# Main attention: reciprocals of the denominators spread by four transfers, and the denominators' transfers moved between the stack loads

## The chip, the cores and the metric

The kernel runs on one core of one Trainium2 chip. The metric is the device time of one execution in microseconds (us). The program is one launch with many stages (linear attention, a mixture of experts, a norm, a second mixture, and the attention layer); only one of the two last stages, the main attention, is changed.

## The reference

The main attention takes four sequences of 1024 tokens with 256 features, in 16 heads of 16. The scores are scaled by a factor for each query and head, and the result is the plain softmax average plus a bias, of which 0.3 goes into the sum with two other attentions:

```python
q = (hidden_states @ Wq + bq).reshape(b, s, NH, HD).transpose(0, 2, 1, 3)
k = (hidden_states @ Wk + bk).reshape(b, s, NH, HD).transpose(0, 2, 1, 3)
v = (hidden_states @ Wv + bv).reshape(b, s, NH, HD).transpose(0, 2, 1, 3)
scores = jnp.einsum('bhqd,bhkd->bhqk', q, k) / jnp.sqrt(jnp.asarray(HD, q.dtype))
mod = jax.nn.sigmoid(hidden_states @ cg_W + cg_b + (cons_vec @ am_W + am_b))
scores = scores * mod.transpose(0, 2, 1)[..., None]
probs = jax.nn.softmax(scores, axis=-1)
ctx = jnp.einsum('bhqk,bhkd->bhqd', probs, v).transpose(0, 2, 1, 3).reshape(b, s, h)
...
ctx = ctx * (1.0 - CAUSAL_W) + causal_ctx * CAUSAL_W
```

## The kernel before

**Tiling.** The function `main_attention` works on one sequence after the other (four "turns": the first and the last written out, the two between in a loop). A turn has four groups `g` of four heads, and a group eight steps `t`, one for each 128 keys. In a step TensorE makes four score tiles of 128x1024 (keys by queries; q and k are held as stacks of six bf16 products, `q_stack` and `k_stack`), ScalarE takes their exponentials into `probs`, and TensorE weighs the values with them into `acc` (`weigh`, one step later). A head's 16 rows of `acc` are followed by a 17th that sums the exponentials: rows 32 j + 16 hold the softmax denominators of the group's four heads.

**Tests.** The maximum of each row of scores must be known before the exponentials. So beside each step TensorE also makes eight score tiles of 128x512 for heads further on (kind "max") into two PSUM banks by turns, and VectorE reduces each (L2020). The maxima of a group for steps 0 to 5 are those of the next group, from step 6 on of the group after that; at step 6 of a group the next group's maxima are joined, transposed (kind "rows") and brought as two bf16 rows into `q_stack` through DRAM by the sync queue (`maxima_rows`, L1742). `Main.tests_at` writes down the order of tests for each step, and TensorE and VectorE follow the same list.

**Denominators.** In step 1 of the next group VectorE copies `acc` to `context` (L2012). The sync queue stores rows 16, 48, 80 and 112 of it to DRAM (L1749) and loads them as 128x32 into `den` (L1751); in step 3 VectorE takes the reciprocals (L2016); the sync queue stores them (L1753) and loads four rows into `rden` (L1756). At the end of step 5 two more tests (kind "den") multiply `rden` with `pick`, a 128x128 matrix of zeros and ones, so that each head's reciprocals stand on its 32 partitions in a PSUM bank (L1852); VectorE multiplies each bank with `context` and 0.3 (L2034), drains, and adds the bias (L2037). `store_result` sends the group's 4 heads to DRAM (L1764).

**Sync queue.** All transfers of the stage are issued by the sync queue in the order that its program has them; it waits where an instruction of it waits. At the start of a turn it waits until all exponentials of the turn before are done, issues the next sequence's `xT` (1 MB, L1725), stores the parts of q and k of heads 8 to 15 (L1730, 768 KB each) and loads them as stacks (L1737: six loads of 256 KB for q, then six for k). At group 2 it does the same with heads 0 to 7 of the next sequence. Only after these come the denominators and then the maxima and the results of the group. GpSimd splits q and k of the next sequence into bf16 parts (`split`, L1709 to L1715) and places the values.

Of the kernel before, what the change touches and what calls it, by code (L numbers as in the profile page):

```python
# [14 lines left out]
P = 128  # L15
BATCH, SEQ, DIM = 4, 1024, 256
TOK = BATCH * SEQ
DC = DIM // P
NT = TOK // P
ST = SEQ // P  # L20
QC = SEQ // 512
# [1554 lines left out]
def take_turns(engine, turn):  # L1576

    turn(0, True, False)
    with engine.Fori(1, BATCH - 1) as b:
        turn(b, False, False)  # L1580
    turn(BATCH - 1, False, True)
# [11 lines left out]
class Main(Turns):  # L1593
# [10 lines left out]
    def __init__(self):  # L1604
        self.first_units = len(self.UNITS)
        self.turn_units = self.STEPS * GROUP + len(self.UNITS)
        self.early = self.MAXIMA * (ST - self.ROWS_AT)
        self.first_tests = [("max", 0, u) for u in range(GROUP * ST * QC)] + [("rows", 0, 0)] + [("max", 1, u) for u in range(self.early)]
        self.tail_tests = QC
        self.turn_tests = GROUPS * (GROUP * ST * QC + 1 + QC)  # L1610

# [3 lines left out]
    def tests_at(self, g, t, first, last):  # L1615
        if t < self.ROWS_AT:
            tests = [("max", g + 1, self.early + self.MAXIMA * t + n) for n in range(self.MAXIMA)]
        else:
            tests = [("max", g + 2, self.MAXIMA * (t - self.ROWS_AT) + n) for n in range(self.MAXIMA)]
            if t == self.ROWS_AT:  # L1620
                tests.insert(self.MAXIMA // 2, ("rows", g + 1, 0))
        if last:
            tests = [x for x in tests if x[1] < GROUPS]
        if t == self.NORMAL_AT and not (first and g == 0):
            tests += [("den", g - 1, chunk) for chunk in range(QC)]
        return tests


def main_attention(nc, d, keep):
# [6 lines left out]
    with ExitStack() as stack:  # L1636
# [7 lines left out]
        cons = m.sb("cons", [HEADS, 1])  # L1644
        pick = m.sb("pick", [P, P])
        proj = [m.sb(f"proj{n}", [P, SEQ]) for n in range(2)]
# [47 lines left out]
        result_out = m.sem("result_out")  # L1694
        N_WEIGHTS = 12
        STACK_DMAS = 2 * len(PRODUCTS)
# [22 lines left out]
        with nc.Block() as block:  # L1719

            @block.sync
            def _(sp):

                def load_xT(b):
                    sp.dma_start(xT[:, :, :].rearrange("p c t -> p (c t)"), d["xn2T"][bass.ds(b * P, P), :]).then_inc(xT_in, 16)  # L1725
# [5 lines left out]

                def load_stacks(b, c):

                    for n, (name, tile) in enumerate((("q", q_stack), ("k", k_stack))):
                        sp.wait_ge(parts_out[n], (b * DC + c + 1) * 16)
                        for r, product in enumerate(PRODUCTS):
                            sp.dma_start(tile[r * HD:(r + 1) * HD, 8 * c:8 * c + 8, :], d[f"{name}_parts"][product[n], c, :, :].rearrange("(h j) t -> j h t", j=HD)).then_inc(stack_in[c], 16)  # L1737

# [6 lines left out]

                def spread_denominators(turn):

                    sp.wait_ge(context_ready, turn + 1)
                    sp.dma_start(d["den"], context[HD:P:32, :]).then_inc(den_out, 16)  # L1749
                    sp.wait_ge(den_out, turn * 16 + 16)  # L1750
                    sp.dma_start(den[:, :], d["den"].rearrange("j (r n) -> (j r) n", n=GROUP * SEQ // P)).then_inc(den_in, 16)  # L1751
                    sp.wait_ge(rden_ready, turn + 1)
                    sp.dma_start(d["rden"].rearrange("j (r n) -> (j r) n", n=GROUP * SEQ // P), den[:, :]).then_inc(rden_out, 16)  # L1753
                    sp.wait_ge(rden_out, turn * 16 + 16)
                    wait(sp, result_ready, turn)
                    sp.dma_start(rden[HD:P:32, :], d["rden"]).then_inc(rden_in, 16)  # L1756

# [8 lines left out]
                def turn(b, first, last):  # L1766
                    sp.wait_ge(unit_used, plan.units_before(b))
                    if not last:
                        load_xT(b + 1)
                    store_parts(b, 1)  # L1770
                    load_stacks(b, 1)
                    for g in range(GROUPS):
                        if g == 2 and not last:
                            store_parts(b + 1, 0)
                            sp.wait_ge(unit_used, plan.scored(b, 2 * ST - 1, last))
                            sp.nop(nofuse=True)
                            load_stacks(b + 1, 0)
                        if not (first and g == 0):
                            spread_denominators(b * GROUPS + g - 1)
                        if not (last and g + 1 == GROUPS):  # L1780
                            maxima_rows((g + 1) % GROUPS, b * GROUPS + g + 1)
                        if g > 0:
                            store_result(b, g - 1)
                        elif not first:
                            store_result(b - 1, GROUPS - 1)

                load_xT(0)
                for n in "zqkv":
                    sp.dma_start(w[n][:, :, :], halves(d[f"l1_w{n}"])).then_inc(weights_in, 16)
                for n in "zqk":  # L1790
                    sp.dma_start(bias[n][:, :], d[f"l1_bias_{n}"]).then_inc(weights_in, 16)
                for dst, src in ((bias_v, "l1_bias_v"), (am_b, "l1_am_b"), (am_w, "l1_am_w"), (cons, "l1_cons"), (pick, "c_pick")):
                    sp.dma_start(dst[:, :], d[src]).then_inc(weights_in, 16)
# [3 lines left out]
                store_parts(0, 0)  # L1797
                load_stacks(0, 0)
                maxima_rows(0, 0)
                take_turns(sp, turn)  # L1800
                spread_denominators(BATCH * GROUPS - 1)
                store_result(BATCH - 1, GROUPS - 1)
# [3 lines left out]
            def _(pe):  # L1806
# [28 lines left out]
                def do_test(b, kind, g, x):  # L1835
                    if kind == "max":

                        if x == 0 and g % 2 == 0:
                            half, of = g % GROUPS // 2, b + g // GROUPS
                            pe.wait_ge(stack_in[half], of * 16 * STACK_DMAS + 16 * STACK_DMAS)  # L1840
                        (j, t), chunk = divmod(x // QC, ST), x % QC
                        h = g % GROUPS * GROUP + j
                        pe.matmul(take_test()[:, :], q_stack[0:STACK, h, t * P:(t + 1) * P], k_stack[0:STACK, h, chunk_at(chunk)], start=True, stop=True).then_inc(test_done, 1)  # L1843
                    elif kind == "rows":
                        tile = take_test()
                        pe.wait_ge(neg_max_ready, b * GROUPS + g + 1)
                        pe.transpose(tile[0:GROUP * ST, 0:P], neg_max[:, :], keep.ident[:, :]).then_inc(test_done, 1)
                    else:

                        if x == 0:  # L1850
                            pe.wait_ge(rden_in, (b * GROUPS + g + 1) * 16)
                        pe.matmul(take_test()[:, :], pick[:, :], rden[:, chunk_at(x)], start=True, stop=True).then_inc(test_done, 1)  # L1852

# [62 lines left out]
                for chunk in range(QC):  # L1916
                    weigh(BATCH - 1, STEPS - 1, chunk, True)
                for chunk in range(QC):
                    do_test(BATCH - 1, "den", GROUPS - 1, chunk)

# [71 lines left out]
            def _(dve):  # L1992
# [21 lines left out]
                def invert(turn):  # L2014
                    dve.wait_ge(den_in, turn * 16 + 16)
                    dve.reciprocal(den[:, :], den[:, :]).then_inc(rden_ready, 1)  # L2016

                def do_test(b, kind, g, x):
                    if kind == "max":
                        dve.tensor_reduce(neg_max_half[:, x // QC, x % QC:x % QC + 1], take_test()[:, :], AX.X, ALU.max, negate=True).then_inc(test_used, 1)  # L2020
                    elif kind == "rows":
# [7 lines left out]
                        dve.tensor_copy(neg_maxT[:, 1, :], max_rest[:, :]).then_inc(rows_ready, 1)  # L2029
                    else:  # L2030
                        into = result[g % 2]
                        if x == 0:
                            wait(dve, result_out, (b * GROUPS + g - 1) * 16 * GROUP)
                        dve.scalar_tensor_tensor(into[:, chunk_at(x)], context[:, chunk_at(x)], 1.0 - CAUSAL_W, take_test()[:, :], ALU.mult, ALU.mult).then_inc(test_used, 1)  # L2034
                        if x == QC - 1:
                            dve.drain()
                            dve.tensor_scalar(into[:, :], into[:, :], bias_v[:, g % GROUPS:g % GROUPS + 1], None, ALU.add).then_inc(result_ready, 1)  # L2037

                def turn(b, first, last):
                    counts["test"] = Count(plan.tests_before(b, first), parity=len(plan.first_tests))  # L2040
                    for s, (g, t, units, tests) in enumerate(plan.steps(first, last)):
# [8 lines left out]
                        for x in tests:  # L2050
                            do_test(b, *x)
                        if ("q", 0) in units or ("q", 1) in units:
                            modulate(plan.unit(b, units[0], last))
# [26 lines left out]
                invert(BATCH * GROUPS - 1)  # L2080
                for chunk in range(QC):
                    do_test(BATCH - 1, "den", GROUPS - 1, chunk)

# [828 lines left out]
```

## Time and profile before

| | |
|---|---|
| runs (3), median | 3614.42 us (3614.17 to 3615.79) |
| the profiled execution | 3612.55 us |
| its span | 3610.8 us |
| main attention, from its first to its last transfer | about 1372 to 2506 us of the span |
| TensorE, VectorE, ScalarE, GpSimd busy | 83%, 65%, 38%, 23% of the span |
| mean granted TensorE clock | 0.902 |

A row of the timeline gives the start in us from the span's start, the duration in us, the engine, the line of the kernel, the operation, what it writes and reads, the shapes, how many instructions are merged in the row, and in brackets the engine's idle time before it with what ended that. Engines are PE (TensorE), DVE (VectorE), ACT (ScalarE), POOL (GpSimd); SPq is the sync queue, whose rows are the issues of transfers and not the transfers.

### The profile page before, as it was taken

The page shows a single profiled execution, that of the slowest core. Times are in us where ns is not written, and L with a number is a line of the kernel's source. Part 1 is how long each engine was busy: PE and PEld are TensorE (multiplying, and loading weights), DVE is VectorE, ACT ScalarE, POOL GpSimd, SP SyncE. Part 2 cuts the span into 40 slices and gives each one's busy share as a digit, 9 for nine tenths or more (in the row PEclk, how much of TensorE's full clock was granted, in tenths as well). Part 3 has the DMA queues.
Part 4 walks back from the last instruction along what each step waited for, and adds up shares of the span by engine and source line. Part 5 has one row for each costly group of instructions (what it writes and reads, how often), then busy time and mean ns, then how long its engine had stood idle before and what let it go on. Part 6 is the DMA issues. An engine that isn't in the chain of part 4 may idle for free. (4 is left out here: it accounts for less than half of the span.)

```text
span 3610.8 us, 45093 instructions
## 1 busy us (share of the span) xinstructions
PE 3001.7 (83%) x14970; PEld 1708.2 (47%) x14971; DVE 2356.1 (65%) x3809; ACT 1367.1 (38%) x1613; POOL 821.7 (23%) x509
## 2 busy tenths in 40 slices
PE   7814899648899894899799899796999999999987
PEld 4513788548899892122222223221444444444443
DVE  4567566455666663876676677683677787776773
ACT  1200333113344441255455455454343443443331
POOL 2300455314444542011011011000211121121210
PEclk9955899768899897699999899998899999999998
DMA  3100444522222224312422321301010111011011
GB/s 121 70 31 0 100 93 93 120 104 74 70 59 58 51 37 80 65 36 26 69 41 25 69 44 22 60 5 50 12 34 7 44 48 42 10 57 56 6 45 59
DMA packets 121861, 189.34 MB, mean 52 GB/s; under 512 B 35453, under 2 KB 85650, under 8 KB 115280
## 3 DMA queue, kind: packets, MB, share of 16 engines
q1 hardware_dynamic: 94960, 152.80, 16.5%
q0 software_dynamic: 26752, 34.64, 5.9%
q8 instruction: 84, 1.38, 0.2%
q14 instruction: 65, 0.53, 0.1%
HBM read 124.65 MB, written 61.08 MB: 51 GB/s over the span
## 5 line engine op out<-in xcount | busy, mean ns | idle before, releaser
L2020 DVE TENSOR_REDUCE main_neg_max_half<-main_test 128x1 f32<-128x512 f32 x1024 | 652.7, 686 | 237.2 <-PE main_test L1843 230.4
L1950 ACT ACTIVATE main_probs<-main_score 128x1024 f32<-128x1024 f32 x512 | 501.7, 1024 | 438.7 <-PE main_score L1858 438.1
L1843 PE MATMUL main_test<-main_k_stack,main_q_stack 96*128 96x512 bf16 x1024 | 388.3, 411 | 114.1 <-DVE main_neg_max_half L2020 73.3
L2549 ACT ACTIVATE packed_probs<-packed_score 128x1024 f32<-128x1024 f32 x256 | 262.7, 1026 | 397.3 <-PE packed_score L2429 394.2
L2668 DVE TENSOR_REDUCE packed_neg_max_half<-packed_test 128x1 f32<-128x512 f32 x512 | 333.1, 686 | 96.2 <-PE packed_test L2410 92.1
L1843 PEld LDWEIGHTS main_test<-main_k_stack,main_q_stack 96*128 96x128 bf16 x1024 | 86.0, 98 | 521.5 <-DVE main_neg_max_half L2020 462.7
L1858 PE MATMUL main_score<-main_q_stack,main_k_stack 98*128 98x512 bf16 x1024 | 314.3, 390 | 19.7 <-ACT main_mod L1934 6.0
L1870 PE MATMUL main_acc<-main_probs,main_v 128*32 128x512 f32 x2048 | 280.0, 616 | 5.9 <-DVE main_context L2012 4.4
L2441 PE MATMUL packed_acc<-packed_probs,packed_v 128*64 128x512 f32 x1024 | 263.4, 622 | 0.0
L2410 PE MATMUL packed_test<-packed_k_a,packed_q_a 128*128 128x512 f32 x512 | 209.2, 451 | 57.5 <-DVE packed_neg_max_half L2668 46.8
L2613 POOL TENSOR_TENSOR packed_q_a<-packed_raw_q,packed_q_a 64x1024 fp32r<-64x1024 f32 x32 | 76.4, 2389 | 663.3 <-DVE packed_k_a L2665 617.1
L2428 PE MATMUL packed_score<-packed_q_a,packed_k_a 128*128 128x512 f32 x512 | 217.0, 424 | 0.2 <-DMA packed_q_b<-scratch_head_max 0.2
L1388 ACT ACTIVATE ffn_hT<-ffn_up,ffn_bias,ffn_scale 128x256 f32<-128x256 f32 x288 | 146.0, 563 | 155.0 <-PE ffn_up L1428 154.9
L2429 PE MATMUL packed_score<-packed_q_b,packed_k_b 128*128 128x512 f32 x512 | 201.9, 394 | 0.0
L2410 PEld LDWEIGHTS packed_test<-packed_k_a,packed_q_a 128*128 128x128 f32 x512 | 98.4, 192 | 144.6 <-DVE packed_neg_max_half L2668 110.0
L1858 PEld LDWEIGHTS main_score<-main_q_stack,main_k_stack 98*128 98x128 bf16 x1024 | 96.8, 100 | 143.0 <-issue 36.8
L2428 PEld LDWEIGHTS packed_score<-packed_q_a,packed_k_a 128*128 128x128 f32 x512 | 96.5, 188 | 123.1 <-issue 70.7
L2441 PEld LDWEIGHTS packed_acc<-packed_probs,packed_v 128*64 128x64 f32 x1024 | 65.6, 139 | 154.0 <-issue 152.1
L1342 POOL DMA_INDIRECT scratch_x<-ffn_result,ffn_add_token x72 | 121.2, 1684 | 74.2 <-DVE ffn_result L1501 62.6
L1709 POOL CAST main_parts<-main_proj 128x1024 bf16<-128x1024 f32 x14 | 14.6, 1042 | 518.7 <-DVE main_proj L2003 511.7
L1333 POOL DMA_INDIRECT ffn_rows<-scratch_xn,ffn_gather_token x76 | 80.5, 1060 | 210.9 <-DVE ffn_gather_token L1475 197.8
L1438 PE MATMUL ffn_down<-keep_ffn_w_high,ffn_h_high 128*128 128x256 f32 x368 | 108.4, 295 | 14.4 <-DVE ffn_h_low L1492 14.4
(398 smaller groups left out, 6307.8 us busy)
## 6 DMA issues: line engine op xcount, KB each, us to landing
keep_ffn_w_raw<-in_l_w SPq DMA_DIRECT2D x16, 1024.0 KB, 6.0
keep_ffn_w_raw<-in_l_w SPq DMA_DIRECT2D x24, 512.0 KB, 4.5
main_q_stack<-scratch_q_parts SPq DMA_DIRECT2D x48, 256.0 KB, 9.7
main_k_stack<-scratch_k_parts SPq DMA_DIRECT2D x48, 256.0 KB, 19.1
packed_rden<-scratch_rden SPq DMA_DIRECT2D x32, 256.0 KB, 3.5
scratch_q_parts<-main_parts SPq DMA_DIRECT2D x8, 768.0 KB, 3.8
scratch_k_parts<-main_parts SPq DMA_DIRECT2D x8, 768.0 KB, 5.9
scratch_xn<-linattn_xn SPq DMA_DIRECT2D x4, 1024.0 KB, 6.6
```

What stands on the lines that cost most here:

```text
L1388: act.activation(hT[:, t, :], up[t // 2][:, t % 2 * WIDE:(t % 2 + 1) * WIDE], ACT.Silu, bias=bias1[n][:, t:t + 1], scale=scale1[n][:, t:t ...
L1843: pe.matmul(take_test()[:, :], q_stack[0:STACK, h, t * P:(t + 1) * P], k_stack[0:STACK, h, chunk_at(chunk)], start=True, stop=True).then_i ...
L1858: last = pe.matmul(tile[:, chunk_at(chunk)], k_stack[0:STACK + MAX_PARTS, h, t * P:(t + 1) * P], q_stack[0:STACK + MAX_PARTS, h, chunk_at( ...
L1870: last = pe.matmul(acc[32 * j:32 * j + 32, chunk_at(chunk)], v[:, t, g * GROUP + j, :], probs[t % 2][j][:, chunk_at(chunk)], start=t == 0, ...
L1950: act.activation(probs[t % 2][j][:, :], take_unit()[:, :], ACT.Exp).then_inc(unit_used, 1)
L2020: dve.tensor_reduce(neg_max_half[:, x // QC, x % QC:x % QC + 1], take_test()[:, :], AX.X, ALU.max, negate=True).then_inc(test_used, 1)
L2410: pe.matmul(take_test()[:, :], q_a[:, h, t * P:(t + 1) * P], k_a[:, h, chunk_at(chunk)], start=True, stop=True).then_inc(test_done, 1)
L2428: pe.matmul(tile[:, chunk_at(chunk)], k_a[:, h, t * P:(t + 1) * P], q_a[:, h, chunk_at(chunk)], start=True, stop=False)
L2429: last = pe.matmul(tile[:, chunk_at(chunk)], k_b[:, h, t * P:(t + 1) * P], q_b[:, h, chunk_at(chunk)], start=False, stop=True)
L2441: last = pe.matmul(acc[own(h), chunk_at(chunk)], v[:, t, h, :], probs[h % 2][t % RING][:, chunk_at(chunk)], start=t == 0, stop=t == ST - 1 ...
L2549: act.activation(probs[h % 2][t % RING][:, :], take_unit()[:, :], ACT.Exp).then_inc(unit_used, 1)
L2668: dve.tensor_reduce(neg_max_half[:, u // QC, u % QC:u % QC + 1], take_test()[:, :], AX.X, ALU.max, negate=True).then_inc(test_used, 1)
```

## The change

The 0/1 matmul is gone, with its matrix and the two tests of kind "den". Instead the sync queue makes four loads, one for each head, whose source row is repeated for 16 partitions, so that `rden` holds them spread; VectorE multiplies `context` with `rden` over 1024 columns in one instruction and adds the bias, behind the tests of step 5 (`normalise`). `spread_denominators` is cut in two: `take_denominators` (store and load of the denominators) now stands between the six q loads and the six k loads of a stack, in groups 0 and 2; the rest stands behind the k loads. In a turn that is not the first, the parts of heads 8 to 15 are stored at the end of the turn before, and `xT` is loaded after `spread_denominators` of group 0.

```diff
--- before.py
+++ after.py
@@ class Main
-        self.tail_tests = QC
-        self.turn_tests = GROUPS * (GROUP * ST * QC + 1 + QC)
+        self.tail_tests = 0
+        self.turn_tests = GROUPS * (GROUP * ST * QC + 1)
...
-        if t == self.NORMAL_AT and not (first and g == 0):
-            tests += [("den", g - 1, chunk) for chunk in range(QC)]
...
@@ main_attention, sync
+                def load_stack(n, b, c):
+
+                    name, tile = (("q", q_stack), ("k", k_stack))[n]
+                    sp.wait_ge(parts_out[n], (b * DC + c + 1) * 16)
+                    for r, product in enumerate(PRODUCTS):
+                        sp.dma_start(tile[r * HD:(r + 1) * HD, 8 * c:8 * c + 8, :], d[f"{name}_parts"][product[n], c, :, :].rearrange("(h j) t -> j h t", j=HD)).then_inc(stack_in[c], 16)
...
-                def spread_denominators(turn):
+                def take_denominators(turn):
 
                     sp.wait_ge(context_ready, turn + 1)
                     sp.dma_start(d["den"], context[HD:P:32, :]).then_inc(den_out, 16)
                     sp.wait_ge(den_out, turn * 16 + 16)
                     sp.dma_start(den[:, :], d["den"].rearrange("j (r n) -> (j r) n", n=GROUP * SEQ // P)).then_inc(den_in, 16)
+
+                def spread_denominators(turn):
+
                     sp.wait_ge(rden_ready, turn + 1)
                     sp.dma_start(d["rden"].rearrange("j (r n) -> (j r) n", n=GROUP * SEQ // P), den[:, :]).then_inc(rden_out, 16)
                     sp.wait_ge(rden_out, turn * 16 + 16)
                     wait(sp, result_ready, turn)
-                    sp.dma_start(rden[HD:P:32, :], d["rden"]).then_inc(rden_in, 16)
+                    for j in range(GROUP):
+                        sp.dma_start(rden[32 * j:32 * j + HD, :], d["rden"][j, :].partition_broadcast(HD)).then_inc(rden_in, 16)
...
                 def turn(b, first, last):
-                    sp.wait_ge(unit_used, plan.units_before(b))
-                    if not last:
-                        load_xT(b + 1)
-                    store_parts(b, 1)
-                    load_stacks(b, 1)
                     for g in range(GROUPS):
-                        if g == 2 and not last:
+                        if g == 0:
+                            if first:
+                                store_parts(b, 1)
+                            sp.wait_ge(unit_used, plan.units_before(b))
+                            sp.nop(nofuse=True)
+                            stacks = b, 1
+                        elif g == 2 and not last:
                             store_parts(b + 1, 0)
                             sp.wait_ge(unit_used, plan.scored(b, 2 * ST - 1, last))
                             sp.nop(nofuse=True)
-                            load_stacks(b + 1, 0)
+                            stacks = b + 1, 0
+                        else:
+                            stacks = None
+                        if stacks:
+                            load_stack(0, *stacks)
+                        if not (first and g == 0):
+                            take_denominators(b * GROUPS + g - 1)
+                        if stacks:
+                            load_stack(1, *stacks)
                         if not (first and g == 0):
                             spread_denominators(b * GROUPS + g - 1)
+                        if g == 0 and not last:
+                            load_xT(b + 1)
                         if not (last and g + 1 == GROUPS):
                             maxima_rows((g + 1) % GROUPS, b * GROUPS + g + 1)
                         if g > 0:
                             store_result(b, g - 1)
                         elif not first:
                             store_result(b - 1, GROUPS - 1)
+                    if not last:
+                        store_parts(b + 1, 1)
...
@@ main_attention, tensor
-                        if x == 0:
-                            pe.wait_ge(rden_in, (b * GROUPS + g + 1) * 16)
-                        pe.matmul(take_test()[:, :], pick[:, :], rden[:, chunk_at(x)], start=True, stop=True).then_inc(test_done, 1)
...
@@ main_attention, vector
+                def normalise(number, g):
+                    into = result[g % 2]
+                    dve.wait_ge(rden_in, (number + 1) * 16 * GROUP)
+                    wait(dve, result_out, (number - 1) * 16 * GROUP)
+                    dve.scalar_tensor_tensor(into[:, :], context[:, :], 1.0 - CAUSAL_W, rden[:, :], ALU.mult, ALU.mult)
+                    dve.drain()
+                    dve.tensor_scalar(into[:, :], into[:, :], bias_v[:, g:g + 1], None, ALU.add).then_inc(result_ready, 1)
...
-                        into = result[g % 2]
-                        if x == 0:
-                            wait(dve, result_out, (b * GROUPS + g - 1) * 16 * GROUP)
-                        dve.scalar_tensor_tensor(into[:, chunk_at(x)], context[:, chunk_at(x)], 1.0 - CAUSAL_W, take_test()[:, :], ALU.mult, ALU.mult).then_inc(test_used, 1)
-                        if x == QC - 1:
-                            dve.drain()
-                            dve.tensor_scalar(into[:, :], into[:, :], bias_v[:, g % GROUPS:g % GROUPS + 1], None, ALU.add).then_inc(result_ready, 1)
...
+                        if t == plan.NORMAL_AT and has_before:
+                            normalise(before, (g - 1) % GROUPS)
...
```

## Rows read from the trace of the kernel before

**Rows 1.** Timeline of the sync queue, start of the second sequence.
```profile
1744.01 0.37 SPq L1725 DMA_DIRECT2D main_xT<-scratch_xn2T  x1
...
1753.94 2.70 SPq L1737 DMA_DIRECT2D main_q_stack<-scratch_q_parts  x6
...
1759.59 0.53 SPq L1749 DMA_DIRECT2D scratch_den<-main_context  x1
1782.26 0.35 SPq L1751 DMA_DIRECT2D main_den<-scratch_den  x1
```

**Rows 2.** Timeline of VectorE: copy of the context, and reciprocals with their waits.
```profile
1751.82 1.22 DVE L2012 COPY main_context<-main_acc 128x1024 f32<-128x1024 f32 x1
...
1783.83 0.35 DVE L2016 RECIPROCAL main_den<-main_den 128x32 f32<-128x32 f32 x1 [18.50 <-DMA main_den<-scratch_den]
...
1913.68 0.35 DVE L2016 RECIPROCAL main_den<-main_den 128x32 f32<-128x32 f32 x1 [2.06 <-DMA main_den<-scratch_den]
...
2051.85 0.35 DVE L2016 RECIPROCAL main_den<-main_den 128x32 f32<-128x32 f32 x1 [6.88 <-DMA main_den<-scratch_den]
...
2313.34 0.35 DVE L2016 RECIPROCAL main_den<-main_den 128x32 f32<-128x32 f32 x1 [12.72 <-DMA main_den<-scratch_den]
```

**Rows 3.** Waits, 1600 to 2500 us: waiting group, releaser, total us, times, longest.
```profile
DVE main_den L2016 <- DMA main_den<-scratch_den: 49.0, 8, 18.5
```

**Rows 4.** Timeline of the sync queue: issues of the maxima, last sequence.
```profile
2271.76 0.34 SPq L1742 DMA_DIRECT2D scratch_max_rows<-main_neg_maxT  x1
...
2341.16 0.32 SPq L1742 DMA_DIRECT2D scratch_max_rows<-main_neg_maxT  x1
...
2395.45 0.33 SPq L1742 DMA_DIRECT2D scratch_max_rows<-main_neg_maxT  x1
```

**Rows 5.** Windows: us, busy of PE, PEld, DVE, ACT, POOL, clock, DMA share, GB/s.
```profile
1784.00:1788.00 4.00, 3.22 (x8) 1.03 (x8) 3.30 (x6) 1.02 (x1) 0.00 (x0) 0.50 0.07 12
```

**Rows 6.** Timeline of ScalarE: exponentials about step 5, and of undisturbed half steps.
```profile
1655.08 1.94 ACT L1950 ACTIVATE main_probs<-main_score 128x1024 f32<-128x1024 f32 x2 [1.22 <-PE main_score L1858]
...
1663.71 1.94 ACT L1950 ACTIVATE main_probs<-main_score 128x1024 f32<-128x1024 f32 x2 [2.65 <-PE main_score L1858]
...
1671.08 1.02 ACT L1950 ACTIVATE main_probs<-main_score 128x1024 f32<-128x1024 f32 x1 [1.81 <-PE main_score L1858]
...
1819.15 1.99 ACT L1950 ACTIVATE main_probs<-main_score 128x1024 f32<-128x1024 f32 x2 [1.16 <-PE main_score L1858]
1822.30 1.99 ACT L1950 ACTIVATE main_probs<-main_score 128x1024 f32<-128x1024 f32 x2 [1.16 <-PE main_score L1858]
```

**Rows 7.** Timeline of VectorE and TensorE: an undisturbed half step; the end of step 5.
```profile
1821.65 2.52 DVE L2020 TENSOR_REDUCE main_neg_max_half<-main_test 128x1 f32<-128x512 f32 x4 [0.63 <-PE main_test L1843]
...
1661.11 2.07 PE L1852 MATMUL main_test<-main_rden,main_pick 128*128 128x512 f32 x4
...
1664.00 0.75 DVE L2037 TENSOR_SCALAR main_result<-main_result,main_bias_v 128x1024 f32<-128x1024 f32 x1
```

**Rows 8.** One line's instructions, last stage: duration in ns, least, median, most.
```profile
L2712 DVE SCALAR_TENSOR_TENSOR packed_heads<-packed_context,packed_rden x32: 1207/1222/5592, 2658.6 to 3586.7; 64x1024 f32<-64x1024 f32 x32
```

**Rows 9.** Timeline of GpSimd and VectorE: last stage, and GpSimd's last split.
```profile
3480.74 5.47 POOL L2624 TENSOR_TENSOR packed_x<-packed_x,packed_b_o 128x2048 f32<-128x2048 f32 x1
3481.77 5.51 DVE L2712 SCALAR_TENSOR_TENSOR packed_heads<-packed_context,packed_rden 64x1024 f32<-64x1024 f32 x1
...
1857.18 1.04 POOL L1715 CAST main_parts<-main_rest 128x1024 bf16<-128x1024 f32 x1
```

**Rows 10.** DMA issues of the page: count, KB each, median us to landing.
```profile
packed_rden<-scratch_rden SPq DMA_DIRECT2D x32, 256.0 KB, 3.5
```

**Rows 11.** Timeline of the sync queue and VectorE: end of the stage.
```profile
2497.18 0.51 SPq L1756 DMA_DIRECT2D main_rden<-scratch_rden  x1
...
2503.60 0.75 DVE L2037 TENSOR_SCALAR main_result<-main_result,main_bias_v 128x1024 f32<-128x1024 f32 x1
```

**Rows 12.** Timeline of TensorE: first projection that reads the new xT.
```profile
1824.81 1.45 PE L1832 MATMUL main_score<-main_xT,main_wz 128*128 128x512 f32 x3
```

More of the change, by code:

```diff
@@ L1644, in main_attention @@
         cons = m.sb("cons", [HEADS, 1])
-        pick = m.sb("pick", [P, P])
         proj = [m.sb(f"proj{n}", [P, SEQ]) for n in range(2)]
@@ L1694, in main_attention @@
         result_out = m.sem("result_out")
-        N_WEIGHTS = 12
+        N_WEIGHTS = 11
         STACK_DMAS = 2 * len(PRODUCTS)
@@ L1730, in store_parts @@
                         sp.dma_start(d[f"{name}_parts"][:, c, :, :].rearrange("s p t -> p s t"), parts[n][:, :, :]).then_inc(parts_out[n], 16)
[L1732 to L1737, printed above, removed]
+                def load_stack(n, b, c):
[3 more added lines that the diff above has]
+                        sp.dma_start(tile[r * HD:(r + 1) * HD, 8 * c:8 * c + 8, :], d[f"{name}_parts"][product[n], c, :, :].rearrange("(h j) t -> j h t", j=HD)).then_inc(stack_in[c], 16)
                 def maxima_rows(g, turn):
@@ L1791, in _ @@
                     sp.dma_start(bias[n][:, :], d[f"l1_bias_{n}"]).then_inc(weights_in, 16)
-                for dst, src in ((bias_v, "l1_bias_v"), (am_b, "l1_am_b"), (am_w, "l1_am_w"), (cons, "l1_cons"), (pick, "c_pick")):
+                for dst, src in ((bias_v, "l1_bias_v"), (am_b, "l1_am_b"), (am_w, "l1_am_w"), (cons, "l1_cons")):
                     sp.dma_start(dst[:, :], d[src]).then_inc(weights_in, 16)
@@ L1797, in _ @@
                 store_parts(0, 0)
-                load_stacks(0, 0)
+                for n in range(2):
+                    load_stack(n, 0, 0)
                 maxima_rows(0, 0)
                 take_turns(sp, turn)
+                take_denominators(BATCH * GROUPS - 1)
                 spread_denominators(BATCH * GROUPS - 1)
@@ L1847, in do_test @@
                         pe.transpose(tile[0:GROUP * ST, 0:P], neg_max[:, :], keep.ident[:, :]).then_inc(test_done, 1)
-                    else:
-                        if x == 0:
-                            pe.wait_ge(rden_in, (b * GROUPS + g + 1) * 16)
-                        pe.matmul(take_test()[:, :], pick[:, :], rden[:, chunk_at(x)], start=True, stop=True).then_inc(test_done, 1)
                 def scores(g, t, j):
@@ L1917, in _ @@
                     weigh(BATCH - 1, STEPS - 1, chunk, True)
-                for chunk in range(QC):
-                    do_test(BATCH - 1, "den", GROUPS - 1, chunk)
             @block.scalar
@@ L2029, in do_test @@
                         dve.tensor_copy(neg_maxT[:, 1, :], max_rest[:, :]).then_inc(rows_ready, 1)
-                    else:
-                        into = result[g % 2]
-                        if x == 0:
-                            wait(dve, result_out, (b * GROUPS + g - 1) * 16 * GROUP)
-                        dve.scalar_tensor_tensor(into[:, chunk_at(x)], context[:, chunk_at(x)], 1.0 - CAUSAL_W, take_test()[:, :], ALU.mult, ALU.mult).then_inc(test_used, 1)
-                        if x == QC - 1:
-                            dve.drain()
-                            dve.tensor_scalar(into[:, :], into[:, :], bias_v[:, g % GROUPS:g % GROUPS + 1], None, ALU.add).then_inc(result_ready, 1)
                 def turn(b, first, last):
@@ L2080, in _ @@
                 invert(BATCH * GROUPS - 1)
-                for chunk in range(QC):
-                    do_test(BATCH - 1, "den", GROUPS - 1, chunk)
+                normalise(BATCH * GROUPS - 1, GROUPS - 1)
 class Packed:
```

## The prediction

> **What bounds the kernel now.** I read the profile from the outside in. The page's chain of what ended last stays in the last stage and shows nothing of the stage that is changed, so I went by the main attention's own windows, some 1480 to 2505 us. There every step of four heads is a ring of three engines: TensorE makes score tiles and 128x512 test tiles, VectorE takes the maximum of each test tile, and TensorE may write a test bank again only when its maximum is taken. The start of the exponentials gives the ring's beat: a pair of them starts every 3.15 us, so an undisturbed step (eight tests) takes 6.29 us [rows 6]. In one half step VectorE works 2.52 us and then waits 0.63 us for a test [rows 7]. So whatever is put on VectorE is free up to about 0.63 us in a half step; what is over that delays the ring, and TensorE with it.
>
> Then I asked which waits break the beat. VectorE's waits for the denominators stand out: 49.0 us in 8 waits in the window from 1600 to 2500 us [rows 3]. The reader should see in time where they fall. The longest are 18.50, 12.72 and 6.88 us, in the first head group of the three later sequences, and one of 2.06 us lies in a third group [rows 2]. These are the groups in which the sync queue loads stacks. In the sequence that starts near 1744 us the queue issues, in order, the 1 MB xT load, the two stores of parts, then six q loads from 1753.94 us, six k loads and only then, at 1759.59 us, the 16 KB store of the denominators; the load that waits for this store leaves at 1782.26 us [rows 1]. VectorE had copied the context by 1753.04 us (1751.82 + 1.22) and wanted the denominators at 1765.33 us (1783.83 - 18.50) [rows 2]. The small store stands behind 3 MB (12 loads of 256 KB): 28.3 us from the first q load to 1782.26 us.
>
> The idle time costs more than itself. A group with no projections in the last sequence takes 54.29 us between two issues of its maxima (2341.16 to 2395.45); the group ahead of it, with the wait of 12.72 us, takes 69.40 us, so 15.11 us more [rows 4]. The surplus of 2.4 us is TensorE at half clock: after the long wait of 18.50 us the granted clock is 0.50 for 4 us, the 1.2 GHz level [rows 5].
>
> **The denominators between the stack loads.** In the first group the new order is: wait until the old sequence's units are used, six q loads, store and load of the denominators, six k loads. The parts of that half are stored at the end of the sequence before, and xT is loaded after the denominators. In the sequence at 1744 us the q loads could then leave at about 1744.3 us (the parts need only the q store ahead of them; xT's issue at 1744.01 shows when the wait was over [rows 1]). Six q loads are half of the 28.3 us, 14.1 us, so they drain near 1758.5 us. The store of the denominators, issued at 1753.1, is then out by about 1758.5, the load lands some 2 us later, near 1760.5 us, and the reciprocal was due at 1765.33: 5 us of margin, no wait. In a third group projections sit in the steps before the reciprocal and the margin is larger; its queue order gains the same half of the stack traffic. So I take all these waits away: 18.50 + 2.4, 12.72 + 2.4, 6.88 + 2.4, 2.06 + 2.4 and about 1 us for two shorter waits in the other third groups. I count the surplus of the clock as 2 us on average, since the short wait may bring less: 40.2 + 8 + 1 = **49 us**. Bounds: 40 (only the idle time comes back) and 51.
>
> What is late next? The k loads leave after the denominators' load, near 1759 us, and drain 14 us later, near 1773 us. The first test that reads them belongs to step 6 of this group, over 40 us after the group's start at 1744 us (six steps and more of 6.29 us), near 1785 us; cover 12 us. The reciprocals' store at 1765.8 us is queued behind the k loads until about 1773 us; the four spreading loads follow. A load of the same kind but four times the size, 256 KB for the last stage's reciprocals, lands in 3.5 us [rows 10], so all four are in by 1780 us at the worst, and the new wait on VectorE comes after the tests of step 5, three steps or 18.9 us after the reciprocal, at about 1784 us. Cover 4 us: nothing, but here is the thinnest spot. Behind that waiting instruction all further maxima are queued, and TensorE behind them. xT is then issued near 1777 us in place of 1744 us; its first use, the projection z in the next group, came at 1824.81 us [rows 12], near 1804 us without the lost 20 us: 27 us of cover. In the first sequence xT also goes behind the stack loads, with over 40 us to its use. The moved stores of parts leave the path at the start of a sequence and come at the end of the one before, behind results that are there by then. One issue of a constant and one memory tile less at the start: nothing, the queue waits there for other work.
>
> **The 0/1 matmul and the spread.** Per group TensorE loses four fp32 matmuls (two test tiles), 2.07 us in a row [rows 7], and the ring loses two turns of the banks. The exponentials show what it costs: step 5 takes 8.63 us (1655.08 to 1663.71), 2.34 us over the 6.29 [rows 6]. Step 6 takes 7.37 us, which is mostly the row of maxima that stays; I put 0.1 us of it down to the bias addition of 0.75 us that spills into it [rows 6, 7]. So the old price is 2.44 us a group.
>
> The new price is a VectorE block behind the tests of step 5: a multiplication of 128x1024 from two SBUF tiles, a drain, and the same 0.75 us addition. The trace has no such multiplication; the last stage's has the same width on half the partitions, with another accumulator tile: 1.222 us in the median, 1.207 at least and 5.592 at most [rows 8]. I take 1.22. With gaps and the joining of the maxima that follows at once (some 0.3 us) the block is 1.22 + 0.75 + 0.3 = 2.3 us. One half step's slack of 0.63 us covers its first part; 2.3 - 0.63 = 1.65 us stay. The gain is 2.44 - 1.65 = 0.8 us, less a little for two more semaphore waits: 0.7 us a group. Fourteen groups have tests behind them: **10 us**. Bounds from both sides: were the block hidden wholly, 2.44 x 14 = 34 us; with a multiplication of 2.4 us, twice the median, the group would lose 0.5 us, 7 us slower in all. The last group of the last sequence has no tests left, so there only TensorE's 2.07 us count, in part: 1 us.
>
> At the end the spreading load leaves at 2497.18 us and the last addition ends at 2504.35 us (2503.60 + 0.75) [rows 11]. The four new loads take some 1.3 us more to issue, land 2 us later, near 2500.6, and 1.22 + 0.1 + 0.75 us follow: 2502.7. With 3.5 us to land it would be 2504.2. I take **1 us** (bounds 0 and 1.7).
>
> **Sum:** 49 + 10 + 1 + 1 = 61 us. The profiled execution took 3612.55 us (its span 3610.8); 3612.55 - 61 = 3551.5. It stood 1.9 us under the median of the runs, 3614.42, so the forecast on that scale is 3553 us.
>
> **The rivals.**
> *The normalisation is held up by GpSimd (slower).* It is the first VectorE operation with two SBUF inputs that stands in the ring in every group. In the last stage the same kind of operation, begun at 3481.77 us, took 5.51 us beside an addition of GpSimd of 5.47 us that began at 3480.74 [rows 9]. At this price every group would pay 5.51 - 1.22 = 4.3 us and a clock that falls, some 2 us: 6.3 x 15 = 94 us, which is 33 us more than the sum gives, so about 3647 us; from 4 us a group the change is no gain. Against it: GpSimd's splitting in the main attention is over at 1858.2 us (1857.18 + 1.04) in that second group [rows 9], and step 5 of it ends about 8.64 + 6.29 x 3 us before the next group, after 1868 us. The other groups show only short copies at their start. Chance 3%.
> The Trainium skill, "SBUF — State Buffer", section "SBUF: two separate sides", says that a VectorE operation with two SBUF inputs and a GpSimd operation that reads SBUF exclude one another for a whole instruction, whoever comes first. The 5.51 us agrees with it; by the rule the new operation is exposed, and it is the timing alone that saves it.
>
> *The wait moves.* The q loads take longer than half (the k parts are still being stored beside them), or the reciprocals stay behind the k loads for more than the 4 us of cover. Then three first groups keep some 3 us of wait and 2 us of clock each: 15 us, so 3568 us. For it speaks the thin cover, against it that each transfer's time above is taken with the traffic on it. Chance 15%.
>
> *The block is hidden.* The ring takes up the 2.3 us over several half steps, each with 0.63 us of slack: gain near 34 us in place of 10, 3529 us. Against it: a ring that waits on itself does not make up lost time, it only has its slack once before the bank is wanted. Chance 8%.
>
> *Nothing is gained:* the half that is now loaded later (k) is missed by the tests of step 6, each first group waits there for what it no longer waits for at step 3, and the spread saves its 10 us at most; about 3605 to 3614 us. The cover of 12 us speaks against it. Chance 4%.
>
> **How the numbers follow.** The forecast has 70%, with its own range of 3545 to 3561 from the 40 to 51 us of the first part and a few us on the second. The range goes out to the moved wait on one side and a part of the hidden block on the other: 3540 to 3570. A measurement of this kernel tells about 0.2% (7 us) from no change. Faster: forecast, moved wait, hidden block and a part of the last case, 0.95; same 0.02; slower 0.03.
>
> **What would show it.** Right: VectorE's waits for the denominators near zero in the first and third groups; groups without projections all near 53.6 us between issues of maxima; step 5 near 8 us; no wait for the spread tile in front of the multiplication. The multiplication at 1.22 us in all groups would clear the first step of its main doubt. Wrong: a wait of microseconds ahead of the multiplication (the transfers come late), tests that wait for stack loads, or a multiplication of over 2 us.

## The result, and the profile after

| | before | after |
|---|---|---|
| median of 4 runs each | 3614.3 us | 3574.81 us |
| ratio, 95% interval | | 0.9887 (0.9869 to 0.9904) |
| profiled execution, its span | 3612.55, 3610.8 us | 3574.78, 3573.0 us |
| main attention, first transfer to the next stage's first | 1136.7 us | 1089.4 us |

The change saves 1.1%, 38 us between the profiled executions where 61 were forecast: faster, but outside the range of 3540 to 3570 us.

**The waits for the denominators are gone.** The timeline of the sync queue and of VectorE, kernel after, start of the second sequence, answers to [rows 1, 2]:

```profile
1746.09 2.73 SPq L1734 DMA_DIRECT2D main_q_stack<-scratch_q_parts  x6
1755.17 0.51 SPq L1746 DMA_DIRECT2D scratch_den<-main_context  x1
1760.91 0.35 SPq L1748 DMA_DIRECT2D main_den<-scratch_den  x1
1761.30 2.87 SPq L1734 DMA_DIRECT2D main_k_stack<-scratch_k_parts  x6
1767.36 0.34 DVE L2025 RECIPROCAL main_den<-main_den 128x32 f32<-128x32 f32 x1
1767.73 0.34 SPq L1753 DMA_DIRECT2D scratch_rden<-main_den  x1
1777.17 1.71 SPq L1757 DMA_DIRECT2D main_rden<-scratch_rden  x4
```

From the issue of the denominators' store to the issue of the load that waits for it 5.7 us pass in place of 22.7, and the reciprocal has no wait in brackets. Of the 49.0 us of [rows 3] the waits view of the kernel after (1560 to 2465 us) leaves 7.0 us in two waits in the last groups, where no test stands behind them, and there alone VectorE waits for the spreading loads too:

```profile
DVE main_result L2031 <- DMA main_rden<-scratch_rden: 10.3, 2, 5.2
DVE main_den L2025 <- DMA main_den<-scratch_den: 7.0, 2, 3.6
```

**Where the rest went.** The issues of the maxima in the last sequence (sync queue, kernel after) answer to [rows 4]:

```profile
2246.41 0.32 SPq L1739 DMA_DIRECT2D scratch_max_rows<-main_neg_maxT  x1
...
2300.10 0.32 SPq L1739 DMA_DIRECT2D scratch_max_rows<-main_neg_maxT  x1
...
2355.57 0.32 SPq L1739 DMA_DIRECT2D scratch_max_rows<-main_neg_maxT  x1
```

The group without a stack load takes 55.47 us, not the 53.6 forecast and more than the 54.29 before, so in it the new normalisation costs more than the old matmul. The exponentials about steps 5 and 6 (ScalarE's timeline, kernel after) answer to [rows 6]; first a group of the second sequence that lost nothing, then the next one:

```profile
1779.38 1.98 ACT L1959 ACTIVATE main_probs<-main_score 128x1024 f32<-128x1024 f32 x2 [1.16 <-PE main_score L1869]
...
1785.67 1.98 ACT L1959 ACTIVATE main_probs<-main_score 128x1024 f32<-128x1024 f32 x2 [1.16 <-PE main_score L1869]
...
1794.64 1.94 ACT L1959 ACTIVATE main_probs<-main_score 128x1024 f32<-128x1024 f32 x2 [1.77 <-PE main_score L1869]
...
1843.93 1.98 ACT L1959 ACTIVATE main_probs<-main_score 128x1024 f32<-128x1024 f32 x2 [1.16 <-PE main_score L1869]
...
1850.22 1.99 ACT L1959 ACTIVATE main_probs<-main_score 128x1024 f32<-128x1024 f32 x2 [1.16 <-PE main_score L1869]
...
1862.27 1.02 ACT L1959 ACTIVATE main_probs<-main_score 128x1024 f32<-128x1024 f32 x1 [4.06 <-PE main_score L1869]
```

Step 5 takes 6.29 us in both. Step 6 takes 8.97 us in the first and 12.05 us in the second (1850.22 to 1862.27), though TensorE's wait for VectorE is as long: 1.66 and 1.67 us in its timeline. What differs is the granted clock (windows of both groups, columns as in [rows 5]):

```profile
1789.47 0.39 PE L1859 MATMUL main_test<-main_k_stack,main_q_stack 96*128 96x512 bf16 x1 [1.66 <-DVE main_neg_max_half L2037]
...
1854.02 0.39 PE L1859 MATMUL main_test<-main_k_stack,main_q_stack 96*128 96x512 bf16 x1 [1.67 <-DVE main_neg_max_half L2037]
```

```profile
1790.00:1792.00 2.00, 1.93 (x11) 0.73 (x15) 1.83 (x6) 1.07 (x2) 0.00 (x0) 1.00 0.01 4
...
1856.00:1858.00 2.00, 2.00 (x9) 0.53 (x11) 1.16 (x4) 1.84 (x2) 0.00 (x0) 0.50 0.00 0
1858.00:1860.00 2.00, 2.00 (x10) 0.13 (x2) 0.30 (x1) 0.21 (x1) 0.00 (x0) 0.50 0.07 16
```

Of the 13 groups whose step 6 has tests, five keep 8.97 us and eight take 10.4 to 12.1 us, two of these with 1.3 us more in step 7: 18 us in all. The multiplication is not the cause, it takes 1.215 us in the median of 16 and never over 1.226 (its line in the kernel after):

```profile
L2031 DVE SCALAR_TENSOR_TENSOR main_result<-main_context,main_rden x16: 1212/1215/1226, 1600.6 to 2459.1; 128x1024 f32<-128x1024 f32 x16
```

**Theory C (clock).** VectorE's block leaves TensorE without work for 1.6 us in the midst of dense work; in some groups the granted clock then falls to the 1.2 GHz level. **Rival O:** the new order of the transfers costs more than was counted. **Rival U:** the loss lies in the unchanged stages: in the profile after, the part ahead of the main attention is 4.1 us longer and the part behind it 5.4 us.

### The profile page after: what moved, and what is told of

Read it like the earlier page. It is cut to its first block and busy times, and to the rows that moved or that the text cites. A ratio compares the mean times of both kernels' runs of the same rounds, so it can differ in the third digit from the quotient of the medians.

```text
span 3573.0 us, 44965 instructions
## 1 busy us (share of the span) xinstructions
PE 2981.2 (83%) x14906; PEld 1699.1 (48%) x14907; DVE 2353.3 (66%) x3793; ACT 1366.9 (38%) x1613; POOL 823.0 (23%) x509
## 5 line engine op out<-in xcount | busy, mean ns | idle before, releaser
L1869 PE MATMUL main_score<-main_q_stack,main_k_stack 98*128 98x512 bf16 x1024 | 316.5, 392 | 24.6 <-issue 8.2
```

Source lines behind the costliest of these rows:

```text
L1869: last = pe.matmul(tile[:, chunk_at(chunk)], k_stack[0:STACK + MAX_PARTS, h, t * P:(t + 1) * P], q_stack[0:STACK + MAX_PARTS, h, chunk_at( ...
```

## The experiments

**The change once more.** The same kernel.

> The changed kernel once more, for its own spread and as the partner of the others. Theory C (clock): behind the normalisation VectorE's block keeps TensorE without work for some 1.6 us in step 6, and in some groups the granted clock falls to half after it; step 6 then takes 10.4 to 12 us in place of 8.97. In the first profile this was so in 8 of 14 groups and cost 18 us. Expected: 3575 us, step 6 again at 8.97 in some groups and 10.4 to 12 in others, not necessarily the same ones. Rival O (order): the loss comes from the new order of the transfers, which is the same in every execution; then the same groups are slow by the same amounts. Rival U (unchanged stages): 9.5 us of the missing gain lie before and behind the main attention (4.1 before, 5.4 behind) and come with the program; then they are there again.

3580.21 us (ratio 0.9913, 0.9896 to 0.9929). Step 6 in us, from the starts of the exponentials, by groups (sequence.group; the last group with tests in step 6 is 3.1), and the mean granted clock over the same step (windows from its start to that of step 7):

```
            0.1   0.2   0.3   1.0   1.1   1.2   1.3  2.0   2.1   2.2   2.3   3.0   3.1
after      10.42 10.51 10.50  8.97 12.05 10.59  8.98  8.97  8.97 12.06  8.97 10.50 10.47
  clock     0.84  0.84  0.84  1.00  0.68  0.84  1.00  1.00  1.00  0.68  1.00  0.84  0.84
once more  10.49  8.87 10.46 10.58  8.97 10.58  8.97 10.57  8.97 12.05  8.98 10.51 10.47
  clock     0.84  1.00  0.84  0.84  1.00  0.84  1.00  0.84  1.00  0.68  1.00  0.84  0.84
```

In all 26 groups step 6 is slow exactly where the clock fell, though TensorE's pause ahead of it is 1.51 to 1.68 us in slow and fast groups alike. Eight groups are slow again, but 1.0 and 2.0 in place of 0.2 and 1.1. The program has the same order both times; an order of transfers that costs the same each time (rival O) doesn't move so. The stage ahead is 3.7 us shorter this time and the one behind 3.2 us longer, with the same program.

**Only the order; only the spread.** The first keeps the matmul, its tests and the load into four rows, the second keeps the old order. One place of the first, against the kernel after:

```diff
...
-                    for j in range(GROUP):
-                        sp.dma_start(rden[32 * j:32 * j + HD, :], d["rden"][j, :].partition_broadcast(HD)).then_inc(rden_in, 16)
+                    sp.dma_start(rden[HD:P:32, :], d["rden"]).then_inc(rden_in, 16)
...
```

> Only the new order of the transfers; the 0/1 matmul and its two tests stay. Theory C: TensorE has the matmuls where the block would leave it idle, so no step 6 over 7.5 us, and the waits for the denominators are gone: 49 us under the kernel before, 3565 us, so faster than the whole change by 8 to 10 us. Rival O and the sum of the prediction: the whole change less the 12 us that the spread saves, so 3587 us.

> Only the spread by four transfers and the one multiplication on VectorE; the transfers stand in the old order. Theory C: the spread by itself saves 11 us in steps 5 and 6 and loses up to 18 us to the half clock: 3614 + 5, between 3610 and 3622 us. The prediction's sum: 12 us under the kernel before, 3602 us. Step 5 at 6.29 us, step 6 at 8.97 or at 10.4 to 12 us.

The order alone: 3574.25 us, ratio 0.9901 (0.9881 to 0.9921), as much as the whole change. The spread alone: 3615.89 us, ratio 1.0008 (0.9996 to 1.002): nothing; its profile has 52.3 us of waits for the denominators, and step 6 at 8.9 to 12.1 us: the clock fell in 7 of the 13 groups. So the spread's own gain of 12 us is eaten in full, as theory C has it, and the prediction's sum for it (3602) falls. With the matmul kept, no step 6 is over 7.50 us and step 3 of the groups with stack loads is 6.29 us. Yet this kernel missed 3565 us by 9. TensorE's timeline shows where: at the loop's jump from the second to the third sequence, first before, then with the order alone:

```profile
2018.46 1.03 PE L1858 MATMUL main_score<-main_q_stack,main_k_stack 98*128 98x512 bf16 x2 [3.29 <-issue]
2024.28 1.93 PE L1870 MATMUL main_acc<-main_probs,main_v 128*32 128x512 f32 x5 [1.23 <-issue]
```

```profile
1995.87 1.03 PE L1876 MATMUL main_score<-main_q_stack,main_k_stack 98*128 98x512 bf16 x2 [5.68 <-issue]
2006.94 1.93 PE L1888 MATMUL main_acc<-main_probs,main_v 128*32 128x512 f32 x5 [6.49 <-issue]
```

The two steps at the jump (the last of the second sequence and the first of the third) take 31.3 us here, 21.2 us before and 24.6 us in the whole change, where 12.3 would be undisturbed. The wait is for nothing that the profile shows. With the new order the q loads leave just there, here at 1990.81 us, and DMA is busy; a few us later every engine stands still for 4 us with the clock at the 1.2 GHz level (windows, order alone):

```profile
1990.00:1994.00 4.00, 0.19 (x1) 0.00 (x0) 1.29 (x2) 0.00 (x0) 0.00 (x0) 1.00 1.04 292
1994.00:1998.00 4.00, 2.13 (x6) 0.72 (x6) 0.64 (x1) 1.02 (x1) 0.00 (x0) 0.64 1.08 131
...
2001.00:2005.00 4.00, 0.00 (x0) 0.00 (x0) 0.00 (x0) 0.00 (x0) 0.00 (x0) 0.50 0.80 98
```

In the old order transfers run there too, xT and two stores (issued from 2014.69 us in the kernel before). The first wait is 3.0 to 3.4 us in the three profiles with the old order and 4.6 to 6.4 us in the five with the new order and a loop, so rival O seems to have a share. Its size stays open: the two steps are over 12.3 us by 6.1, 9.0 and 11.5 us in the first three and by 7.2 to 19.0 us in the five. The 3 us by which the whole change is over the kernel before, and the 10 us of the order alone, are differences between single executions.

**The block in pieces.** The whole change, with the multiplication in two halves and the bias a step later (`weighted` is the multiplication of one half):

```diff
...
-                        for x in tests:
-                            do_test(b, *x)
-                        if t == plan.NORMAL_AT and has_before:
-                            normalise(before, (g - 1) % GROUPS)
+                        for half in range(QC):
+                            for x in tests[len(tests) * half // QC:len(tests) * (half + 1) // QC]:
+                                do_test(b, *x)
+                            if t == plan.NORMAL_AT and has_before:
+                                weighted(before, (g - 1) % GROUPS, half)
+                        if t == plan.NORMAL_AT + 1 and has_before:
+                            add_bias((g - 1) % GROUPS)
...
```

> The whole change, with VectorE's block cut in pieces: the multiplication of the first 512 columns after the first half of step 5's tests, that of the second 512 after the second half, the bias addition behind the tests of step 6. Each piece is about the 0.63 us that VectorE waits in a half step. Theory C: TensorE is nowhere idle for 1.6 us, no half clock, step 5 at most 6.6, step 6 about 7.4, so 1.5 us in each of 14 groups and the 18 us besides: 3575 - 35 = 3540 us. Rival O: only the 1.5 us a group: 3555 us.

3541.28 us, ratio 0.98 (0.9784 to 0.9817). Step 5 takes 6.50 us and step 6 7.14 to 7.38 in all 13 groups. (One step 5 took 7.83: VectorE, which needs the reciprocals half a step earlier here, waited 1.24 us for the spreading loads, and TensorE paused for 1.09 us with the clock at 1.00.) First ScalarE's timeline, the starts of steps 6 and 7 of one group, then TensorE's wait and the clock in it:

```profile
1840.12 1.94 ACT L1959 ACTIVATE main_probs<-main_score 128x1024 f32<-128x1024 f32 x2 [1.37 <-PE main_score L1869]
...
1847.50 1.94 ACT L1959 ACTIVATE main_probs<-main_score 128x1024 f32<-128x1024 f32 x2 [1.77 <-PE main_score L1869]
```

```profile
1842.34 0.39 PE L1859 MATMUL main_test<-main_k_stack,main_q_stack 96*128 96x512 bf16 x1 [0.29 <-DVE main_neg_max_half L2040]
```

```profile
1842.00:1846.00 4.00, 3.50 (x22) 1.02 (x18) 3.49 (x9) 2.00 (x3) 0.00 (x0) 1.00 0.02 4
```

The same work on the same engine is 34 us cheaper than in the first four runs of the change, 39 us cheaper than in its second four. TensorE waits 0.29 us in place of 1.67, and the clock over step 6 is 1.00 in all 13 groups. About half of the gain is the clock (18 us), the other half the shorter block (1.4 us in each of 13 groups, as against the groups at full clock).

**The block longer.** The multiplication is issued twice, each time with a drain behind it.

> The whole change with the multiplication issued twice, so VectorE's block behind step 5 is 1.3 us longer. Theory C (clock): TensorE is without work for some 2.9 us in each of the 14 groups, so the granted clock falls in all of them and not in 8 of 14: 14 x 1.3 = 18 us, and some 1.5 us more in the six groups that had kept it, 9 us: about 3602 us, step 6 nowhere under 11 us. Without an effect of the clock on the time: 3575 + 18 = 3593 us, step 6 near 10.3 us in the groups that had 8.97.

3618.11 us, ratio 1.0006 (0.9996 to 1.0017), 16 us over what theory C gave. TensorE's pause grows to 2.8 to 3.3 us, and step 6 is 11.5 to 13.4 us in all 13 groups: the direction is that of theory C, and no group escapes, but the price was set too low. Steps 6 and 7 of the 13 groups are 37 us longer together than in the first profile of the change, 2.9 us each: 17 us are the 1.3 us of longer block in each, 20 us the clock.

**The loop written out,** on the version in pieces:

```diff
-    turn(0, True, False)
-    with engine.Fori(1, BATCH - 1) as b:
-        turn(b, False, False)
-    turn(BATCH - 1, False, True)
+    for b in range(BATCH):
+        turn(b, b == 0, b == BATCH - 1)
```

> The version with VectorE's block cut in pieces, and the two middle sequences written out in place of the loop. Theory J (jump): where the loop jumps back, TensorE waits for instructions behind the new order's transfers (5 to 6.3 us of idle time in place of 3.3, and a second wait of 2 to 6.5 in place of 1.2, with the half clock on top): the two steps there take 12 to 13 and 12 to 19 us in place of 6.1 and 6.3. Written out there is no jump: both steps fall to 6.1 to 6.3 us, 14 us in all: 3541 - 14 = 3527 us. If these steps are slow for the transfers alone and not for the jump, nothing changes: 3541 us. Longer code could cost fetches elsewhere: then the steps at the other borders would show it.

3535.32 us, ratio 0.9765 (0.9748 to 0.9783). The two steps at the border take 6.08 and 6.29 us (13.03 and 13.48 in the loop); the transfers are the same and keep DMA as busy (window below), so they are not the cause alone. Whether the jump would cost anything without them no run shows.

```profile
1982.00:1986.00 4.00, 3.73 (x20) 0.99 (x19) 3.37 (x6) 2.43 (x3) 0.00 (x0) 1.00 1.06 309
```

Of the 14 us about half came out: the first step of groups 1 and 3 takes 13.00 us in place of 11.72, as it does in the first sequence of every kernel (with a second step like it 6 us in all), and the first group of the stage 2.6 us more. By its median it is the fastest version here, though its runs (3527 to 3538 us) and those of the version in pieces (3536 to 3544 us) overlap.

**The kernel before once more.**

> The kernel before once more, one look. Rival U (unchanged stages): if the 4.1 us ahead of the main attention and 5.4 us behind it come with the changed program, this execution has them at 1372 us and 1102 us again, as the first profile of it. If they are the spread between executions, they lie elsewhere by some us. The main attention itself 1136.7 us within 2 us, no step 6 over 7.5 us.

One execution, 3621.51 us, main attention 1133.4 us (3 us off), no step 6 over 7.5 us. The stage starts at 1379.14 us, and from the next stage's start at 2512.50 us to the end of the span 1107.3 us pass: the part ahead is 7 us and the part behind 5 us longer than in the first profile, with the same program. So differences like those of rival U come without the change; of nine profiles the one on which the sum was made has the shortest part ahead and the shortest part behind. A shift of a few us by the change is not excluded: the medians differ by 34 to 40 us, the main attention's own times by 44 to 47.

## Why the prediction was wrong

- *The waits for the denominators (49 us):* right. Step 3 of the six groups is back at 6.29 us, 49 us together. The queue ran as forecast, some 2 us later: store out after the q loads, the spreading loads in ahead of step 5's end, no wait of VectorE.
- *What is late next:* nothing in the stack loads, the maxima or xT, and no wait moved: the time is near the 3568 us of that rival for another reason. But "the moved stores of parts leave the path at the start of a sequence" counted only who waits on the sync queue. At the loop's jump TensorE waits by itself while transfers run; between the two profiles these two steps are 3 us longer, with the order alone 10 us.
- *The old price of 2.44 us, the multiplication of 1.22 us, the block of 2.3 us:* right (8.63 to 6.29 us; 1.215; 1600.61 to 1603.04 is 2.4 us). In the groups at full clock the gain was 0.85 us, forecast 0.7 to 0.8. It is 13 groups that have tests in step 6, not 14.
- *"2.3 - 0.63 = 1.65 us stay":* this is the step that failed. It made VectorE's block a delay and nothing more. TensorE stands still for that delay, and in eight of 13 groups its clock halves behind it, which costs another 1.5 to 4.4 us each, 18 us in all. The term of 10 us so came out at 11 - 18 = -7 us; without the clock the profiled execution would have taken some 3556 us, inside the range. The same effect stood in the working of the first part, as 2 us for each long wait, and was not asked for in the second.
- *The rivals:* GpSimd never met the multiplication. (The working for that has a slip: 8.64 + 6.29 x 3 us ahead of the next group is 1857 us, not after 1868. By the starts of the exponentials step 5 ended at 1871.1 us, so GpSimd's end at 1858.2 us was early enough all the same.) The hidden block was set aside rightly as it stands; cut in pieces it is nearly that. The case that the matmul is worth keeping, as in the order alone, was missing.
- *The end of the stage:* the last addition ends at 2461.17 us, 18.1 us after the last step's first exponential, 19.7 before: 1.6 us, forecast 1 (bounds 0 to 1.7).

The account between the two profiles: 49.4 (waits) + 11.0 (13 groups x 0.85) + 2.7 (the last two groups) + 1.6 (end) - 18.4 (clock) - 3.3 (jump) + 4.3 (the rest, nearly all in the first two steps of the stage, which last 11.8 to 16 us from one execution to the next: chance, not forecast) = 47.3 us in the main attention, less 9.5 us in the other stages (two executions of the kernel before differ there by 12 us) = 37.8 us.

## What to carry to other kernels

Work that is moved off TensorE to a helper should be cut to the helper's slack per beat: here a block that was longer stopped TensorE, and a stop of 1.5 to 1.7 us cost up to 4.4 us more through the clock. Where a small transfer is due behind large ones in the same queue, its place in the order was worth 49 us, far more than the operation that was saved. At a loop's jump, look at what transfers run there.

## What the runs showed of the hardware

- A pause of TensorE of 1.5 to 1.7 us between dense stretches came with the half clock in eight of 13 groups, in changing groups from one execution to the next (seven of 13 with the spread alone); pauses of 2.8 to 3.3 us in all 13; pauses of up to 0.57 us, and one of 1.09 us, in none. What decides in a single group stays open. The Trainium skill, "TensorE: Matmul & The Clock Gate", section "A second HAM failure mode: psum-queue depth-cycling", describes a kernel whose short pauses between groups of matmuls make the clock swing; the rows agree.
- The loop's jump cost 6 to 19 us once in each execution with a loop, and nothing when it was written out (steps of 6.08 and 6.29 us). The Trainium skill, "Runtime: NRT & Kernel Launch", section "Instruction fetch mechanics", says that a taken branch out of the fetched pages has to wait for a DMA. That agrees with waits for "issue" of 3.0 to 3.4 us in the old order and 4.6 to 6.4 us beside the q loads of the new one; that it is this fetch was inferred, not measured.
